# Products by passes, one block of statistics, an adding DMA and a turned state read from PSUM, in the opening of an eight-core graph-network kernel

## The chip, the cores and the metric

The kernel runs on all eight cores of one Trainium2 chip; each core takes its own eighth of the batch and no core talks to another. The metric is device time in microseconds of the slowest core. The kernel before takes 122.32 us (median of three runs, 122.08 to 122.39).

## The reference

32 graphs of 256 nodes with 256 features each are layer-normalised and clipped at zero, go through three steps of a gated graph network with one shared adjacency matrix, and are added to the input:

```python
h = jnp.maximum(_layernorm(x), 0.0)
for _ in range(3):
    a = jnp.einsum('nm,bmd->bnd', adj, h)              # in_mat and out_mat are both adj
    av = jnp.concatenate([a, a], axis=-1)
    z = sigmoid(_lin(av, w3_w, w3_b) + _lin(h, u3_w, u3_b))
    r = sigmoid(_lin(av, w4_w, w4_b) + _lin(h, u3_w, u3_b))
    hv = tanh(_lin(av, w5_w, w5_b) + _lin(r * h, u5_w, u5_b))
    h = (1.0 - z) * h + z * hv
return x + h
```

All data are float32.

## The kernel before, in words

**Tiling.** A core has four graphs in two groups of two (`GROUPS`, `GB`). A group's state is kept twice: natural (nodes on the partitions, `nat`) for the aggregation, and turned (features on the partitions, `hT`) for the products with the weights. A segment `s` is one step of one group, so there are six, `s = 0` and `1` being the first steps of groups 0 and 1. Since both halves of a weight matrix see the same aggregate, they are summed once (`w_sum`); the z product is taken on top of the r product with the difference of `w3` and `w4` (`w_diff`, called W34).

**Precision.** Each float32 operand is split into a high half, rounded by ScalarE, and a low half, the remainder, made by VectorE (DVE). A product is three matmuls, high by high, low by high and high by low, all added in PSUM. `triple` issues the three together.

**Order of the work.** It is written out by hand, one list per engine, with semaphores between the lists. Every engine runs its list strictly in order, so an instruction that waits holds all behind it. TensorE (L429 to L503): 13 warm-up matmuls on ones; turn graph 0 of group 0, aggregate it (`first_aggregate`), six bridge matmuls on ones (L438), its product with `u3` (`first_u3`); the same for graph 1 without the bridge; then r (W4), hv (W5), z (W34) and hv (U5) of segment 0; turn and aggregate group 1; then segments 1 to 5. In those the order is u3, W4, W5, W34, U5, and `r_product` waits for the low half of the aggregate, `a_lo`, once per chunk of 128 features. ScalarE (L592 on) rounds, applies sigmoid and tanh, and normalises group 1. DVE (L779 on) makes statistics, low halves, sums of weights and the state's update. GpSimd raises variances to -1/2 (`inverse_root`, L293). SP issues the loads in the order of L240 to L251 and moves the new natural state through DRAM.

**Names that the change touches.** `split_matrix` makes a weight's low half (`mat_lo`, counted by `mat_ready`); `round_matrix` its high half; `difference` makes `w_diff`; `split_turned` the turned state's low half from `ps_t`; `copy_turned` copies that state from PSUM to `hT`; `make_rh`, `make_delta`, `make_state` read `hT`; `split_a` makes `a_lo`. DVE's list, from group 0's second graph on, runs so up to the bias sums, group 1's statistics and W34:

```python
split_matrix(ADJ)
split_turned(0, 0)
...
sum_halves("w4")
sum_halves("w5")
split_turned(0, 1)
split_matrix(W4)
split_a(0, 0)
split_a(0, 1)
split_matrix(W5)
sum_halves("w3")
difference()
```

Of the kernel before, what the change touches and what calls it, by code (L numbers as in the profile page):

```python
# [8 lines left out]
ALU = mybir.AluOpType  # L9
# [4 lines left out]
P = 128  # L14
# [5 lines left out]
BRIDGE = 6  # L20
# [8 lines left out]
def gnn_kernel(nc, x, adj_t, weights, bias_cols_in, bias_rows_in, out):  # L29
# [21 lines left out]
    with ExitStack() as ctx:  # L51
# [15 lines left out]
        w_nat = {k: sb(f"{k}_nat", [P, 2 * KC, D]) for k in ("w3", "w4", "w5")}  # L67
# [60 lines left out]
        loaded = {k: sem(f"{k}_loaded") for k in ("adj", "u3", "w4", "w5", "w3", "u5", "bias")}  # L128
# [86 lines left out]

        def ps_z_nat(i):

            return ps_t[:, i // 2, (i % 2) * D:(i % 2 + 1) * D]
# [20 lines left out]
        def _(sp):  # L239
# [11 lines left out]
            sp.dma_start(bias_rows[:], bias_rows_in).then_inc(loaded["bias"], 16)  # L251
# [30 lines left out]
        def _(pool):  # L282
# [27 lines left out]
        def _(pe):  # L310
# [27 lines left out]
            def aggregate_group(s):  # L338

                pe.wait_ge(a_split, KC * s)  # L340
                for c in range(KC):
# [3 lines left out]
                    for b in range(GB):  # L345
                        mm = aggregate(s % GROUPS, c, b)
# [11 lines left out]
            def first_aggregate(b):  # L358

                half = slice(b * N, (b + 1) * N)  # L360
                pe.wait_ge(mat_hi_ready, ADJ + 1)
                for m in range(NCH):
                    i = b * NCH + m

                    pe.wait_ge(first_split, i + 1)
                    for c in range(KC):
                        cols = slice(c * P, (c + 1) * P)

                        pe.matmul(ps_a[:, c, half], nat_hi[0][:, i, cols], mat_hi[:, ADJ, m, :],
                                  start=i == 0, stop=False, skip_group_check=True)  # L370
                        pe.matmul(ps_a[:, c, half], nat_lo[0][:, i, cols], mat_hi[:, ADJ, m, :],
                                  start=False, stop=False, skip_group_check=True)
                pe.wait_ge(mat_ready, ADJ + 1)
                for c in range(KC):
                    for m in range(NCH):
# [3 lines left out]
                    if b == GB - 1:  # L379
                        mm.then_inc(agg_done, 1)  # L380
# [544 lines left out]
```

## Time and profile before

| | |
|---|---|
| median of the runs | 122.32 us |
| the profiled execution | 121.99 us, span 120.4 us on its slowest core |
| spans of the eight cores | 120.1 to 120.4 us |
| mean granted TensorE clock | 0.989 to 1.000 |
| TensorE busy | 112.7 us (94% of the span) |
| DVE, ScalarE, GpSimd busy | 82.2, 60.8, 7.4 us |

Times below are microseconds from the first instruction of the slowest core. PE is TensorE, DVE VectorE, ACT ScalarE, POOL GpSimd, SP the engine that issues most DMAs. A row of a timeline is one instruction, or several of one kind in a row (x2): its start, the time to the end of the last, the line of the code, what it writes and reads, and in brackets how long the engine sat idle before it and who ended that. Consecutive instructions of an engine overlap a little, so a busy time is longer than the distance between two starts. `x_in`, `normed`, `nat_hi`, `a_lo` and so on are the program's tile names.

### The profile page before, as it was taken

The page shows a single profiled execution, that of the slowest core. Times are in us where ns is not written, and L with a number is a line of the kernel's source. Part 1 is how long each engine was busy: PE and PEld are TensorE (multiplying, and loading weights), DVE is VectorE, ACT ScalarE, POOL GpSimd, SP SyncE. Part 2 cuts the span into 40 slices and gives each one's busy share as a digit, 9 for nine tenths or more (in the row PEclk, how much of TensorE's full clock was granted, in tenths as well). Part 3 has the DMA queues.
Part 4 walks back from the last instruction along what each step waited for, and adds up shares of the span by engine and source line. Part 5 has one row for each costly group of instructions (what it writes and reads, how often), then busy time and mean ns, then how long its engine had stood idle before and what let it go on. Part 6 is the DMA issues. An engine that isn't in the chain of part 4 may idle for free.

```text
span 120.4 us, 1950 instructions; the slowest of 8 cores (120.1 to 120.4 us)
## 1 busy us (share of the span) xinstructions
PE 112.7 (94%) x587; PEld 95.1 (79%) x587; DVE 82.2 (68%) x150; ACT 60.8 (51%) x100; POOL 7.4 (6%) x16
## 2 busy tenths in 40 slices
PE   4978989999999999999999999999999999999960
PEld 3756977888988888988888978888988889888960
DVE  0468799974999807988419698159787088846672
ACT  3152593599656547166373258272564561176050
POOL 4202000300000000000000000000000000000530
PEclk9999999999999999999999999999999999999997
DMA  2999900000004520025400107300225100255404
GB/s 68 156 276 311 315 10 8 0 3 0 0 0 178 124 52 0 0 87 141 113 7 5 63 29 180 79 0 0 87 101 143 25 0 0 90 144 118 170 21 163
DMA packets 9516, 9.83 MB, mean 82 GB/s; under 512 B 1185, under 2 KB 7073, under 8 KB 9506
## 3 DMA queue, kind: packets, MB, share of 16 engines
q1 hardware_dynamic: 9074, 9.45, 27.3%
q10 hardware_dynamic: 432, 0.26, 0.8%
q8 instruction: 5, 0.08, 0.3%
q14 instruction: 5, 0.04, 0.1%
HBM read 6.04 MB, written 3.67 MB: 81 GB/s over the span
## 4 chain that ended last, share of the span: by engine, by line
PE 82%; DVE 6%; issue 4%; DMA 2%; POOL 1%; ACT 1%; DVEq 1%; ACTq 0%; POOLq 0%
PE ps_r L313 14%; PE ps_r L315 14%; PE ps_r L314 14%; PE ps_h L314 9%; PE ps_h L315 9%; PE ps_h L313 9%; PE ps_a L313 4%; PE ps_a L314 4%; PE ps_a L315 4%; DMA x_in<-dram_x 2%; POOL rstd L296 1%; DVE stats L656 1%; DVE hT_lo L701 1%; DVE normed L681 1%; DVE nat_lo L687 1%
## 5 line engine op out<-in xcount | busy, mean ns | idle before, releaser
L313 PE MATMUL ps_r<-a_hi,mat_hi 128*128 128x512 f32 x48 | 19.1, 398 | 0.0
L315 PE MATMUL ps_r<-a_hi,mat_lo 128*128 128x512 f32 x48 | 19.0, 397 | 0.0
L314 PE MATMUL ps_r<-a_lo,mat_hi 128*128 128x512 f32 x48 | 19.0, 395 | 0.0
L775 DVE TENSOR_TENSOR nat_lo<-moved,nat_hi 128x512 fp32r<-128x512 f32 x8 | 5.2, 688 | 15.7 <-ACT nat_hi L589 15.7
L547 ACT ACTIVATE a_hi<-ps_a 128x512 fp32r<-128x512 f32 x12 | 7.1, 599 | 15.7 <-PE ps_a L315 15.6
L569 ACT ACTIVATE z<-ps_r,bias_z 128x512 f32<-128x512 f32 x12 | 8.2, 689 | 11.6 <-PE ps_r L315 11.6
L313 PE MATMUL ps_r<-hT_hi,mat_hi 128*128 128x512 f32 (+1 forms) x28 | 10.4, 373 | 1.1 <-DVE mat_lo L719 0.5
L313 PE MATMUL ps_a<-mat_hi,nat_hi 128*128 128x256 f32 x40 | 11.4, 284 | 0.0
L315 PE MATMUL ps_a<-mat_hi,nat_lo 128*128 128x256 f32 x40 | 11.3, 281 | 0.0
L314 PE MATMUL ps_a<-mat_lo,nat_hi 128*128 128x256 f32 x40 | 11.2, 281 | 0.0
L555 ACT ACTIVATE r<-ps_r,bias_r 128x512 f32<-128x512 f32 x12 | 8.2, 689 | 6.0 <-PE ps_r L315 6.0
L313 PEld LDWEIGHTS ps_r<-a_hi,mat_hi 128*128 128x128 f32 x48 | 9.0, 188 | 2.3 <-issue 0.3
L315 PEld LDWEIGHTS ps_r<-a_hi,mat_lo 128*128 128x128 f32 x48 | 9.0, 188 | 2.2
L314 PEld LDWEIGHTS ps_r<-a_lo,mat_hi 128*128 128x128 f32 x48 | 9.1, 189 | 2.1
L724 DVE TENSOR_TENSOR a_lo<-ps_a,a_hi 128x512 fp32r<-128x512 f32 x12 | 8.2, 689 | 3.3 <-ACT a_hi L547 3.3
L314 PE MATMUL ps_r<-hT_lo,mat_hi 128*128 128x512 f32 (+1 forms) x28 | 10.1, 362 | 0.0
L315 PE MATMUL ps_r<-hT_hi,mat_lo 128*128 128x512 f32 (+1 forms) x28 | 10.1, 362 | 0.0
L731 DVE TENSOR_TENSOR rh<-r,hT 128x512 f32<-128x512 f32 x12 | 8.1, 690 | 2.9 <-ACT r L555 2.8
L561 ACT ACTIVATE rh_hi<-rh 128x512 fp32r<-128x512 f32 x12 | 7.5, 634 | 2.6 <-DVE rh L731 2.3
L736 DVE TENSOR_TENSOR rh_lo<-rh,rh_hi 128x512 fp32r<-128x512 f32 x12 | 8.1, 690 | 0.8 <-ACT rh_hi L561 0.2
L306 POOL TENSOR_TENSOR kept<-x_in,zh_less_h 128x256 f32<-128x256 f32 x4 | 2.8, 735 | 88.4 <-DVE zh_less_h L863 88.4
L314 PE MATMUL ps_h<-a_lo,mat_hi 128*128 128x512 f32 x20 | 8.0, 398 | 0.0
(114 smaller groups left out, 247.6 us busy)
## 6 DMA issues: line engine op xcount, KB each, us to landing
bounce<-blocks SPq DMA_DIRECT2D x10, 256.0 KB, 2.0
moved<-bounce SPq DMA_DIRECT2D x38, 64.0 KB, 2.3
w_nat<-dram_w SPq DMA_DIRECT2D x3, 512.0 KB, 8.3
u_nat<-dram_u SPq DMA_DIRECT2D x2, 256.0 KB, 7.8
x_in<-dram_x SPq DMA_DIRECT2D x1, 512.0 KB, 9.2
dram_out<-y_out SPq DMA_DIRECT2D x1, 512.0 KB, 3.2
dram_out<-y_out SPq DMA_DIRECT2D x3, 128.0 KB, 2.0
x_in<-dram_x SPq DMA_DIRECT2D x2, 128.0 KB, 2.5
```

The costliest lines, as they stand in the source:

```text
L306: nc.gpsimd.tensor_tensor(kept[:, i], x_in[1][:, i], zh_less_h[:, i], ALU.subtract).then_inc(kept_ready, 1)
L313: pe.matmul(dst, st_hi, mv_hi, start=first, stop=False, skip_group_check=True)
L314: pe.matmul(dst, st_hi, mv_lo, start=False, stop=False, skip_group_check=True)
L315: return pe.matmul(dst, st_lo, mv_hi, start=False, stop=last, skip_group_check=True)
L547: nc.scalar.activation(a_hi[:, c, :], ps_a[:, c, :], ACT.Copy).then_inc(a_hi_ready, 1)
L555: nc.scalar.activation(r[:, o, :], ps_r[:, o, :], ACT.Sigmoid, bias=bias_r[:, o:o + 1]).then_inc(r_ready, 1)
L561: nc.scalar.activation(rh_hi[:, c, :], rh[:, c, :], ACT.Copy).then_inc(rh_hi_ready, 1)
L569: nc.scalar.activation(z[:, o, :], ps_r[:, o, :], ACT.Sigmoid, bias=bias_z[:, o:o + 1]).then_inc(z_ready, 1)
L724: nc.vector.tensor_tensor(a_lo[:, c, :], ps_a[:, c, :], bits(a_hi[:, c, :]), ALU.subtract).then_inc(a_split, 1)
L731: nc.vector.tensor_tensor(rh[:, c, :], r[:, c, :], hT[q][:, c, :], ALU.mult).then_inc(rh_ready, 1)
L736: nc.vector.tensor_tensor(rh_lo[:, c, :], rh[:, c, :], bits(rh_hi[:, c, :]), ALU.subtract).then_inc(rh_split, 1)
L775: nc.vector.tensor_tensor(chunk(nat_lo[q], k), moved_chunk(q, k), chunk(bits(nat_hi[q][:]), k), ALU.subtract).then_inc(nat_split, 1)
```

## The change

- TensorE's opening runs by passes: for each product all high-by-high matmuls first, then those with the second kind of half, then the third (`one_pass`, `by_pass`). The count of matmuls is the same, but each pass waits only for the halves that it reads. The bridge matmuls are gone.
- `w3` is loaded as two halves: the first by SP ahead of `w5`, the second by a DMA from GpSimd that adds to the first in memory.
- DVE's list is reordered: group 1's four statistics stand in one block ahead of the difference and W5's low half; `split_turned(0, 0)` stands behind group 0's second statistics; `bias_row` stands last before segment 1.
- Group 1 is rounded and split one graph at a time. Its turned state is rounded by ScalarE ahead of `make_hv(0)` and split by DVE ahead of the first `delta`. It is not copied; in segment 1 the three operations that read it take it from PSUM with the clip at zero fused in, `delta` with its sign turned.

The diff, cut to its core:

```diff
             sp.dma_start(w_nat["w4"][:], weights["w4"]).then_inc(loaded["w4"], 16)
+            sp.dma_start(w_sum["w3"][:], weights["w3"][:, 0:KC]).then_inc(loaded["w3"], 16)
             sp.dma_start(w_nat["w5"][:], weights["w5"]).then_inc(loaded["w5"], 16)
-            sp.dma_start(bias_cols[:], bias_cols_in).then_inc(loaded["bias"], 16)
-            sp.dma_start(w_nat["w3"][:], weights["w3"]).then_inc(loaded["w3"], 16)
+            sp.dma_start(bias_cols[:], bias_cols_in).then_inc(loaded["cols"], 16)
...
             for b in range(GB):
                 inverse_root(0, batch(b), b + 1)
+            pool.wait_ge(loaded["w3"], 16)
+            pool.dma_start(w_sum["w3"][:], weights["w3"][:, KC:2 * KC], accum_op=ALU.add).then_inc(w_summed["w3"], 16)
             inverse_root(1, slice(0, RB), GB + 1)
...
             def first_aggregate(b):
...
+                pe.wait_ge(first_hi_ready, (b + 1) * NCH)
+                one_pass(nat_hi, mat_hi, True, False)
+                pe.wait_ge(first_split, (b + 1) * NCH)
+                one_pass(nat_lo, mat_hi, False, False)
                 pe.wait_ge(mat_ready, ADJ + 1)
...
+                one_pass(nat_hi, mat_lo, False, b == GB - 1)
...
+                pe.wait_ge(hT_hi_ready, b + 1)
+                pe.wait_ge(mat_hi_ready, U3 + 1)
+                one_pass(mat_hi, hT_hi, True)
                 pe.wait_ge(hT_split, b + 1)
+                one_pass(mat_hi, hT_lo, False)
+                pe.wait_ge(mat_ready, U3 + 1)
+                one_pass(mat_lo, hT_hi, False)
+
+            def by_pass(dst, mat, mv_hi, mv_lo, hi_ready, lo_ready, first, done):
...
+                pe.wait_ge(mat_hi_ready, mat + 1)
+                for k in range(KC):
+                    for o in range(KC):
+                        hi_ready(o, k)
+                        one(o, k, mat_hi, mv_hi, first and k == 0, False)
+                pe.wait_ge(mat_ready, mat + 1)
                 for o in range(KC):
...
+                        one(o, k, mat_lo, mv_hi, False, False)
+                for o in range(KC):
+                    for k in range(KC):
+                        lo_ready(k)
+                        mm = one(o, k, mat_hi, mv_lo, False, not first and k == KC - 1)
...
             first_aggregate(0)
-            for _ in range(BRIDGE):
-                pe.matmul(ps_h[:, 0, :], ones[:, 0:P], ones[:], start=True, stop=True, skip_group_check=True)
-            pe.wait_ge(mat_ready, U3 + 1)
...
-            r_product(0)
-            pe.wait_ge(mat_ready, W5 + 1)
-            hv_products(0, W5)
...
+            by_pass(ps_r, W4, a_hi, a_lo, lambda o, k: pe.wait_ge(a_hi_ready, k + 1),
+                    lambda k: pe.wait_ge(a_split, k + 1), False, r_pre_done)
+            by_pass(ps_h, W5, a_hi, a_lo, lambda o, k: None, lambda k: None, True, None)
+            by_pass(ps_r, W34, a_hi, a_lo, lambda o, k: pe.wait_ge(r_ready, o + 1), lambda k: None, False, z_pre_done)
+            by_pass(ps_h, U5, rh_hi, rh_lo, lambda o, k: pe.wait_ge(rh_hi_ready, k + 1),
+                    lambda k: pe.wait_ge(rh_split, k + 1), False, hv_pre_done)
...
             make_z(0)
+            round_turned(1, range(GB))
             make_hv(0)
 
             for s in range(1, SEGS):
-                if s == 1:
-                    round_turned(1, range(GB))
                 round_a(s)
                 if s == 1:
-                    copy_turned(1)
...
+                    if s == 1:
+
+                        nc.vector.scalar_tensor_tensor(out=by_batch(rh, c), in0=ps_turned_chunk(c), scalar=0.0,
+                                                       in1=by_batch(r, c), op0=ALU.max,
+                                                       op1=ALU.mult).then_inc(rh_ready, 1)
...
             split_matrix(ADJ)
-            split_turned(0, 0)
             dve.wait_ge(x0_loaded[2], 16)
             statistics(0, batch(1))
             mean_variance(0, batch(1), 3)
             variance_eps(0, batch(1), 2)
+            split_turned(0, 0)
             split_matrix(U3)
...
             sum_halves("w4")
-            sum_halves("w5")
             split_turned(0, 1)
             split_matrix(W4)
             split_a(0, 0)
             split_a(0, 1)
-            split_matrix(W5)
-            sum_halves("w3")
-            difference()
-
-            dve.wait_ge(loaded["bias"], 16 * 2)
+            sum_halves("w5")
+
+            dve.wait_ge(loaded["cols"], 16)
...
             dve.wait_ge(x1_loaded, 16)
-            statistics(1, batch(0))
+            statistics(1, slice(0, RB))
+            mean_variance(1, slice(0, RB), 4)
+            variance_eps(1, slice(0, RB), 3)
+            difference()
+            split_matrix(W5)
+            make_rh(0)
+            negate_mean()
             split_matrix(W34)
...
             split_matrix(U5)
             split_rh(0)
+            for b in range(GB):
+                split_second(b)
+            for b in range(GB):
+                split_turned(1, b)
+            dve.wait_ge(loaded["rows"], 16)
             nc.vector.tensor_tensor(bias_row[:], bias_rows[:, 0], bias_rows[:, 1], ALU.add).then_inc(bias_row_ready, 1)
-            split_second()
...
                 make_zdelta(s - 1, 0)
-                if s == 1:
-                    for b in range(GB):
-                        split_turned(1, b)
                 make_delta(s - 1, 1)
```

## Rows read from the trace of the kernel before

**Rows 1.** The page's chain that ended last, share of the span by engine.

```profile
PE 82%; DVE 6%; issue 4%; DMA 2%; POOL 1%; ACT 1%; DVEq 1%; ACTq 0%; POOLq 0%
```

**Rows 2.** TensorE's timeline, 10 to 18 us: start, us, instruction, count [idle <-releaser].

```profile
11.98 0.35 PE L313 MATMUL ps_r<-hT_hi,mat_hi 128*128 128x256 f32 x1 [0.50 <-DVE mat_lo L719]
...
13.47 0.60 PE L354 MATMUL ps_t<-ident,normed 128*128 128x128 f32 x4
...
16.13 0.36 PE L313 MATMUL ps_r<-hT_hi,mat_hi 128*128 128x256 f32 x1 [0.48 <-DVE hT_lo L701]
...
17.64 0.39 PE L313 MATMUL ps_r<-a_hi,mat_hi 128*128 128x512 f32 x1
```

**Rows 3.** VectorE's timeline, 25 to 37 us, same columns.

```profile
25.83 0.41 DVE L821 TENSOR_TENSOR bias_row<-bias_rows 1x256 f32<-1x256 f32 x1
...
29.92 0.69 DVE L742 TENSOR_TENSOR delta<-hv,hT 128x512 f32<-128x512 f32 x1 [0.51 <-ACT hv L575]
...
31.32 1.28 DVE L701 SCALAR_TENSOR_TENSOR hT_lo<-ps_t,hT_hi 128x512 fp32r<-128x512 f32 x2
32.52 0.68 DVE L742 TENSOR_TENSOR delta<-hv,hT 128x512 f32<-128x512 f32 x1
...
36.12 0.69 DVE L724 TENSOR_TENSOR a_lo<-ps_a,a_hi 128x512 fp32r<-128x512 f32 x1
```

**Rows 4.** VectorE's timeline, 10 to 16 us.

```profile
10.93 0.17 DVE L667 TENSOR_SCALAR var_eps<-mean_var 128x2 f32<-128x2 f32 x1
11.03 0.69 DVE L719 TENSOR_TENSOR mat_lo<-u_nat,mat_hi 128x512 fp32r<-128x512 f32 x1
12.39 0.74 DVE L681 TENSOR_SCALAR normed<-x_in,mean_var,rstd 128x256 f32<-128x256 f32 x2 [0.67 <-POOL rstd L296]
...
14.10 1.29 DVE L707 TENSOR_TENSOR w_sum<-w_nat 128x512 f32<-128x512 f32 x2
```

**Rows 5.** GpSimd's timeline, the roots of group 0.

```profile
5.31 0.71 POOL L296 TENSOR_TENSOR rstd<-var_eps,neg_half 128x2 f32<-128x2 f32 x1 [2.83 <-DVE var_eps L667]
11.24 1.04 POOL L296 TENSOR_TENSOR rstd<-var_eps,neg_half 128x2 f32<-128x2 f32 x1 [5.23 <-DVE var_eps L667]
```

**Rows 6.** ScalarE's timeline, the rounding of W4.

```profile
14.88 0.63 ACT L511 ACTIVATE mat_hi<-w_sum 128x512 fp32r<-128x512 f32 x1
```

**Rows 7.** VectorE's timeline, 16 to 24 us.

```profile
16.50 1.28 DVE L724 TENSOR_TENSOR a_lo<-ps_a,a_hi 128x512 fp32r<-128x512 f32 x2
...
19.77 0.15 DVE L808 TENSOR_TENSOR bias_z<-bias_cols 128x2 f32<-128x2 f32 x1
...
21.29 0.75 DVE L656 BATCH_NORM_STATS2 stats<-x_in 128x6 f32<-128x256 f32 x2
...
22.63 0.17 DVE L667 TENSOR_SCALAR var_eps<-mean_var 128x4 f32<-128x4 f32 x1
```

**Rows 8.** TensorE's timeline, 23 to 38 us.

```profile
23.25 0.40 PE L313 MATMUL ps_r<-a_hi,mat_hi 128*128 128x512 f32 x1
...
28.88 1.03 PE L354 MATMUL ps_t<-ident,normed 128*128 128x128 f32 x8
...
37.16 0.40 PE L313 MATMUL ps_r<-a_hi,mat_hi 128*128 128x512 f32 x1
```

**Rows 9.** The page's GB/s in 40 slices; DMA issues: count, KB, us to landing.

```profile
GB/s 68 156 276 311 315 10 8 0 3 0 0 0 178 124 52 0 0 87 141 113 7 5 63 29 180 79 0 0 87 101 143 25 0 0 90 144 118 170 21 163
...
bounce<-blocks SPq DMA_DIRECT2D x10, 256.0 KB, 2.0
...
x_in<-dram_x SPq DMA_DIRECT2D x1, 512.0 KB, 9.2
```

**Rows 10.** ScalarE's timeline, 29 to 32 us.

```profile
29.12 1.27 ACT L575 ACTIVATE hv<-ps_h,bias_h 128x512 f32<-128x512 f32 x2
30.27 1.10 ACT L536 ACTIVATE hT_hi<-ps_t 128x512 fp32r<-128x512 f32 x2
```

**Rows 11.** The warm-up line L431: ns min/median/max of one, first and last start.

```profile
L431 PE MATMUL ps_h<-ones x13: 395/628/766, 1.7 to 6.7; 128*128 128x512 f32 x13
```

More of the change, by code:

```diff
@@ L127, in gnn_kernel @@
         x1_loaded = sem("x1_loaded")
-        loaded = {k: sem(f"{k}_loaded") for k in ("adj", "u3", "w4", "w5", "w3", "u5", "bias")}
+        loaded = {k: sem(f"{k}_loaded") for k in ("adj", "u3", "w4", "w5", "w3", "u5", "cols", "rows")}
         ident_zero = sem("ident_zero")
@@ L360, in first_aggregate @@
                 half = slice(b * N, (b + 1) * N)
-                pe.wait_ge(mat_hi_ready, ADJ + 1)
[L362 to L372, printed above, removed]
@@ L373, in first_aggregate, with one_pass @@
-                pe.wait_ge(mat_ready, ADJ + 1)
-                for c in range(KC):
-                    for m in range(NCH):
-                        mm = pe.matmul(ps_a[:, c, half], nat_hi[0][:, b * NCH + m, c * P:(c + 1) * P],
-                                       mat_lo[:, ADJ, m, :], start=False, stop=b == GB - 1 and m == NCH - 1,
-                                       skip_group_check=True)
-                    if b == GB - 1:
-                        mm.then_inc(agg_done, 1)
+                def one_pass(nat, mat, first, stop):
+                    for c in range(KC):
+                        for m in range(NCH):
+                            mm = pe.matmul(ps_a[:, c, half], nat[0][:, b * NCH + m, c * P:(c + 1) * P],
+                                           mat[:, ADJ, m, :], start=first and b == 0 and m == 0,
+                                           stop=stop and m == NCH - 1, skip_group_check=True)
+                        if stop:
+                            mm.then_inc(agg_done, 1)
@@ L382, in first_u3, with one_pass @@
+                pe.wait_ge(mat_hi_ready, ADJ + 1)
+                pe.wait_ge(first_hi_ready, (b + 1) * NCH)
+                one_pass(nat_hi, mat_hi, True, False)
+                pe.wait_ge(first_split, (b + 1) * NCH)
+                one_pass(nat_lo, mat_hi, False, False)
+                pe.wait_ge(mat_ready, ADJ + 1)
+                one_pass(nat_hi, mat_lo, False, b == GB - 1)
             def first_u3(b):
                 half = slice(b * N, (b + 1) * N)
-                pe.wait_ge(hT_split, b + 1)
+                def one_pass(mat, turned_state, first):
+                    for o in range(KC):
+                        for k in range(KC):
+                            pe.matmul(ps_r[:, o, half], mat[:, U3, k, o * P:(o + 1) * P],
+                                      turned_state[0][:, k, half], start=first and b == 0 and k == 0,
+                                      stop=False, skip_group_check=True)
@@ L386, in first_u3 @@
                 for o in range(KC):
-                    cols = slice(o * P, (o + 1) * P)
                     for k in range(KC):
-                        triple(ps_r[:, o, half], mat_hi[:, U3, k, cols], mat_lo[:, U3, k, cols],
-                               hT_hi[0][:, k, half], hT_lo[0][:, k, half], b == 0 and k == 0, False)
+                        one(o, k, mat_lo, mv_hi, False, False)
+                for o in range(KC):
+                    for k in range(KC):
+                        lo_ready(k)
+                        mm = one(o, k, mat_hi, mv_lo, False, not first and k == KC - 1)
+                    if done is not None:
+                        mm.then_inc(done, 1)
@@ L710, in difference @@
             def difference():
[L711 removed]
+                dve.wait_ge(w_summed["w3"], 16)
                 dve.wait_ge(w_summed["w4"], 1)
```

80 lines of the change are left out of this document (45 added, 35 removed).

## The prediction

> **What bounds the kernel now.** I read the page's chain of waits first [rows 1]: TensorE holds 82% of the span, so from some point on nothing but matmuls counts. Then I looked for the places where TensorE still waits. Its timeline shows them all in the first 17 us: before the first product with `u3` (0.50 us, for the low half of that matrix) and before the second one (0.48 us, for the turned state's low half) [rows 2]. From the first W4 matmul at 17.64 us to the end there is no gap worth a name. So the change can win only ahead of 17.64 us, and it loses whatever new wait it makes behind that point; nothing later can give a loss back. Third, I read VectorE's and ScalarE's timelines up to 38 us as a list of due times. Every DVE instruction on 128x512 holds the engine 0.60 us (the second `delta` starts 1.20 us after a pair of `hT_lo`) and ends 0.69 us after its start [rows 3].
>
> **The change, part by part.** All instants are in the profiled core's time.
>
> *First 18 us.* `split_turned(0,0)`, one 128x512 instruction, goes from ahead of group 0's second statistics to behind them. So `var_eps` starts 0.60 us earlier (10.93 becomes 10.33) and ends at 10.50; GpSimd's root then runs from 10.64 to 11.68 at the 1.04 us that it took [rows 4, 5]. DVE has by then done `hT_lo` and `u3`'s low half (same place as before, 11.03), so normalising starts at 11.79, not 12.39: 0.60 earlier [rows 4]. If the root takes the 0.71 us of its first call, the start is about 11.7; one more lengthening of 0.33 us makes it 12.1 [rows 5]. The products by passes let TensorE work on high halves while low halves are made; the six bridge matmuls go. They cost nothing today, since TensorE waits behind them anyway. The second turn can start 0.09 us after normalising ends at 12.53, at 12.62 rather than 13.47. From it to W4 the old kernel takes 4.17 us, 0.48 of them the wait for `hT_lo` [rows 2]; with high halves first that wait is covered, so 12.62 + 3.69 = 16.31 is when W4 starts: 1.33 us earlier.
>
> *What is late next: W5's low half.* In the new order DVE does, after `a_lo`, the sum of `w5`, three bias sums, all four statistics of group 1, their aggregation, `var_eps`, the difference, and only then W5's low half, which TensorE now wants after four matmuls of W5. Counted out: the `w5` sum no longer stands before `split_turned`, so the `w4` sum starts at 14.10 - 0.60 = 13.50 and ends at 14.19 [rows 4]. ScalarE rounds W4 from 0.09 us later (it did so at 14.88, 0.09 after the old sum's end) for 0.63 us, to 14.91 [rows 6]. W4's low half starts on DVE at 15.02, the two `a_lo` at 15.62, and they hold it to 16.82. The `w5` sum takes it to 17.42, the biases (0.07 us apart) to 17.63. From two statistics to `var_eps` took 22.63 - 21.29 = 1.34 us, and two more statistics are 0.73: 19.70. `var_eps` +0.10, difference +0.60: W5's low half starts at 20.40 and ends at 21.09 [rows 4, 7]. A matmul whose weights come from a DVE result starts 0.26 us after it (mat_lo from 11.03 ends 11.72, matmul at 11.98) [rows 2, 4]: 21.35. TensorE would have come for it at 16.31 + 12 x 0.2346 + 4 x 0.2346 = 20.06 (24 matmuls took 28.88 - 23.25 = 5.63 us [rows 8]). So 1.3 us of wait appears where there was none. Eight matmuls remain of W5: 21.35 + 1.88 = 23.23, against 23.25 for W34 today. The head's whole gain is given back. W34 and U5 then run as before (their low halves follow W5's at 0.6 us steps, behind `rh`), and group 1's turn starts at T = 28.86 against 28.88: **-0.02 us**, between -0.3 (a quick root and shorter latencies) and +0.3 (a slow root).
>
> *Loads and the accumulating DMA.* `w3` comes in two halves, the second added in memory by a DMA from GpSimd; DVE loses one 0.60 us sum. The loads all run dry at about 15 us (slices of 3 us: 315 GB/s, then 10) [rows 9]; `w5` now has 256 KB more ahead of it, about 0.8 us at that rate, and is wanted at 16.8, x1 at 17.6: hidden. No row shows an accumulating DMA, nor one from GpSimd. It can be issued at 11.8, behind the second root, and is wanted at 19.80. Of the transfers shown, 2.0 us is the quickest and 9.2 the slowest to land [rows 9]: 13.8 to 21.0, so from nothing to +1.2 us. A gain below nothing is not possible, since DVE stands at 19.80 by its own work. I take landing after the loads have drained, near 17, so no cost. The Trainium skill, "DMA: Bandwidth & Descriptors", section "Anatomy of one DMA — SWDGE (gpsimd) path", fits 2.0 us plus bytes over 436 GB/s; an estimate from it for 256 KB is 2.6 us, landing at 14.4, with the same sum.
>
> *Group 1's turned state.* It is no longer copied (ScalarE loses two 0.55 us activations off the path), but read from PSUM by three kinds of fused operation. `hT_lo` is such an operation now and takes 1.28 for two, as plain ones do [rows 3]: 0, within 0.05 us each. Statistics, normalising and rounding of group 1 in halves end near 26.8 us, ahead of T. What costs is the order. ScalarE now rounds group 1's turned state *before* group 0's `hv`, and DVE splits it before the first `delta`. Four transposes end 0.60 us after they start [rows 2], so ScalarE starts at T + 0.70; two roundings hold it 1.08 (the pair of 30.27 ended 1.10 after it began), so `hv` starts at T + 1.78, not T + 0.24 as today (29.12) [rows 10]. DVE runs the two splits from T + 1.41 (0.60 + 0.11 behind ScalarE) to T + 2.61, then `bias_row`, which was early before (0.41 us, at 25.83) and now stands here, to T + 3.02, then the first `delta`, whose `hv` has ended by then (two take 1.27). Today it starts at 29.92 = T + 1.04, and from the second `delta` (32.52) to the end of the second `a_lo` (36.12 + 0.69) are 4.29 us; between the two `delta`s lie 1.40 us without the two splits. New: 3.02 + 1.40 + 4.29 = T + 8.71, against T + 7.93 [rows 3]. TensorE takes the second `a_lo` at 37.16 = T + 8.28 today [rows 8]; with 0.1 to 0.26 us of latency it now does at T + 8.9: **+0.6 us**, between +0.2 and +0.8.
>
> *Sum.* -0.02 + 0.6 = +0.55 us on the profiled execution's 121.99 (span 120.4 and 1.6 around it), 122.5. The median of the runs, 122.32, lies 0.33 above that execution; carried over, **122.9 us**.
>
> **Rivals.**
> 1. *The second `a_lo` is in time.* Speaking for it: TensorE reaches that stage with a few tenths of slack. Against: DVE does the same instructions plus `bias_row` from a start 0.37 us later. It decides if the second `a_lo` ends before T + 8.1. Then 122.3.
> 2. *Faster: DVE delivers W5's low half before TensorE wants it.* One place (the block of statistics), price up to 1.3 us, deciding point: W5's split ends before 20.4, and the total turns faster even with the +0.6. For: `w3`'s sum is gone, and in the old order TensorE never waited for this half. Against: the statistics block stands ahead of it in an in-order engine, and no row shows these instructions running quicker. All of it: 122.9 - 1.2 = 121.7.
> 3. *The accumulating DMA lands late.* `difference`, W34 and W5's half all queue behind its wait on DVE, and TensorE behind these. Past 19.8 each us costs a us; at the slowest row, 21.0, 124.1.
> 4. *GpSimd cannot write the DMA's descriptors beside a busy DVE.* GpSimd's root took 0.71 us beside an idle DVE and 1.04 beside a busy one [rows 5], so the two do touch. If the issue is held until DVE itself stops at the wait at 19.8, landing comes 2.0 us later, and the time is 124.9. By the Trainium skill, "SBUF — State Buffer", section "SBUF: two separate sides", DVE operations that use both ports lock GpSimd out of descriptor writing. Against it here: 256 elements cost DVE 0.37 us in normalising and in statistics alike [rows 4, 7], so neither shows a doubled rate.
> 5. *TensorE's clock falls.* Without the bridge it idles in pieces between 9.8 and 12.6 us. A warm-up matmul took up to 766 ns early and 395 late [rows 11], 1.2 against 2.4 GHz. If the second batch's matmuls ran at half rate (12 of them take 1.51 us from 16.13 on [rows 2]), its aggregation alone would push `a_lo`, and with it DVE's chain, by 1.5 us: 124.4.
>
> **How the numbers follow.** My forecast 0.42, its own range 122.5 to 123.2; rival 1 0.20; rival 2 0.16; rival 3 0.09; rival 4 0.05; rival 5 0.08. Of my forecast three parts in ten of the whole lie above 122.69 and 0.12 below. A measurement of this kernel tells 0.3% (0.37 us) from no change. Slower: 0.30 + 0.09 + 0.05 + 0.08 = 0.52. Same: 0.12 + 0.15 of rival 1 + 0.03 of rival 2 = 0.30. Faster: 0.05 + 0.13 = 0.18. The range 121.8 to 124.0 leaves out rival 4, most of rival 5 and the fast end of rival 2, together under 0.2.
>
> **What would show it.** In the changed kernel's trace: W4 at about 16.3 us; a wait of about 1.3 us on TensorE inside W5 put down to W5's `mat_lo`; W34 at 23.2; group 1's turn near 28.9; two waits for `a_lo` in the second segment, and its second half of W4 near 37.8. Wrong it is if DVE's `w_diff` waits for the DMA, if W5 runs without a gap, if the second W4 half comes at 37.2 or before, or if matmuls between 10 and 16 us take twice their time.

## The result and the profile after

The changed kernel takes 123.08 us (median; 122.62 to 125.08) against 122.32 of the kernel before, measured beside it. The ratio is 1.0057, with a 95% interval of 1.0036 to 1.0078: slower by 0.44 to 0.95 us. The slowest execution, 125.08 us, in which one core took 123.2 us at a mean clock of 0.978, is left out of the ratio, and such executions of all ratios and medians below. In a second comparison the change gave 1.0043 (1.0022 to 1.0063). The profiled execution took 122.62 us with a span of 120.8, against 121.99 and 120.4.

The page's chain that ended last, and TensorE's waits (engine, tile, line, releaser: us in total, times, longest), in the changed kernel:

```profile
PE 70%; DVE 10%; issue 6%; DMA 5%; ACT 3%; POOL 1%; POOLq 1%; DVEq 1%; ACTq 0%
```

```profile
PE ps_h L413 <- DVE mat_lo L752: 1.2, 1, 1.2
...
PE ps_r L397 <- DVE hT_lo L734: 0.7, 1, 0.7
PE ps_r L322 <- DVE a_lo L757: 0.4, 2, 0.2
```

TensorE held 82% of the chain before [rows 1] and holds 70% now: the chain runs through VectorE and ScalarE for longer. The waits say where. The two that the prediction feared are both there, one of 1.2 us inside W5 and a pair of 0.4 us for `a_lo`. TensorE's timeline gives their instants (start, us, instruction, count [idle <-releaser]):

```profile
12.63 0.60 PE L365 MATMUL ps_t<-ident,normed 128*128 128x128 f32 x4
...
16.21 1.10 PE L413 MATMUL ps_r<-a_hi,mat_hi 128*128 128x512 f32 x4
...
21.27 1.18 PE L413 MATMUL ps_h<-a_hi,mat_lo 128*128 128x512 f32 x4 [1.16 <-DVE mat_lo L752]
...
23.23 1.10 PE L413 MATMUL ps_r<-a_hi,mat_hi 128*128 128x512 f32 x4
...
28.85 1.03 PE L365 MATMUL ps_t<-ident,normed 128*128 128x128 f32 x8
...
35.80 0.47 PE L322 MATMUL ps_r<-a_hi,mat_hi 128*128 128x512 f32 x1 [0.24 <-DVE a_lo L757]
...
37.60 0.47 PE L322 MATMUL ps_r<-a_hi,mat_hi 128*128 128x512 f32 x1 [0.16 <-DVE a_lo L757]
```

W4 starts 1.43 us earlier than in [rows 2], the wait inside W5 takes 1.16 us of that back, W34 starts at 23.23 against 23.25 [rows 8], and group 1's turn at 28.85 against 28.88. Behind the turn the second half of W4 comes at T + 8.75, where it came at T + 8.28. VectorE's timeline shows why, the answers to [rows 3, 4, 7]:

```profile
10.53 0.17 DVE L700 TENSOR_SCALAR var_eps<-mean_var 128x2 f32<-128x2 f32 x1
...
17.67 1.40 DVE L689 BATCH_NORM_STATS2 stats<-x_in 128x6 f32<-128x256 f32 x4
...
19.83 0.69 DVE L746 TENSOR_TENSOR w_diff<-w_sum 128x512 f32<-128x512 f32 x1
20.44 0.69 DVE L752 TENSOR_TENSOR mat_lo<-w_sum,mat_hi 128x512 fp32r<-128x512 f32 x1
...
31.45 0.40 DVE L876 TENSOR_TENSOR bias_row<-bias_rows 1x256 f32<-1x256 f32 x1
31.78 0.67 DVE L788 TENSOR_TENSOR delta<-hv,hT 128x512 f32<-128x512 f32 x1
...
36.77 0.68 DVE L757 TENSOR_TENSOR a_lo<-ps_a,a_hi 128x512 fp32r<-128x512 f32 x1
```

W5's low half stands behind the statistics and the difference, at 20.44. The first `delta` starts at T + 2.93 (it was T + 1.04), behind the turned state's split and `bias_row`, and the second `a_lo` ends at T + 8.60. On ScalarE group 1's rounding goes ahead of `hv`, as [rows 10] shows it the other way round:

```profile
29.55 1.08 ACT L570 ACTIVATE hT_hi<-ps_t 128x512 fp32r<-128x512 f32 x2 [1.92 <-PE ps_t L365]
30.52 1.27 ACT L609 ACTIVATE hv<-ps_h,bias_h 128x512 f32<-128x512 f32 x2
```

GpSimd's timeline, and the line of the DMA issues for the adding DMA (count, KB, us from issue to landing):

```profile
10.85 0.70 POOL L303 TENSOR_TENSOR rstd<-var_eps,neg_half 128x2 f32<-128x2 f32 x1 [3.94 <-DVE var_eps L700]
12.32 1.04 POOL L309 DMA_DIRECT2D w_sum<-dram_w  x1 [0.77 <-DMA w_sum<-dram_w]
```

```profile
w_sum<-dram_w POOLq DMA_DIRECT2D x1, 256.0 KB, 4.3
```

The root took 0.70 us, not the 1.04 of [rows 5]. The DMA was issued at 12.32 and landed at 16.6; VectorE's `w_diff` at 19.83 did not wait for it.

**One core is not enough.** The slowest core of this execution had its first root at 6.20 us, that of [rows 5] at 5.31; the roots of the eight cores start between 5.12 and 6.20 here and between 5.30 and 5.51 before. They differ with the loads of `x0`, and in other executions of unchanged loads too (5.21 to 6.93 in one below). The kernel before was not undisturbed either: on its profiled core the first aggregation waits 0.86 us for a low half, behind a late load of the adjacency matrix, where core 0 waits 0.27. [rows 2] start behind it:

```profile
8.41 0.36 PE L369 MATMUL ps_a<-mat_hi,nat_hi 128*128 128x256 f32 x1 [0.86 <-DVE nat_lo L687]
```

So I cut every profiled execution into stretches that each core measures from its own first root: root to T; T to the first W5 matmul of the second segment; from there to the end of the span. With the median of eight cores (and the least for the first stretch), the median core span over all comparable runs, and the time that lies outside the slowest core's span:

| kernel | root to T: least, median | T to W5 | W5 to end | core span | outside | ratio to before (95%) |
|---|---|---|---|---|---|---|
| before | 22.87, 23.25 | 9.67 | 81.90 | 120.2 | 1.64 | 1 |
| changed | 22.65, 22.67 | 10.22 | 81.75 | 120.4 | 1.86 | 1.0057 (1.0036-1.0078) |
| after_again | 22.65, 22.65 | 10.23 | 81.71 | 120.4 | 1.84 | 1.0043 (1.0022-1.0063) |
| copied | 22.64, 22.70 | 10.22 | 81.69 | 120.4 | 1.85 | 1.0047 (1.0019-1.0075) |
| after_76 | 22.65, 22.79 | 10.22 | 81.78 | 120.4 | 1.86 | 1.0021 (1.0000-1.0043) |
| w5_early | 21.26, 21.36 | 10.24 | 81.89 | 119.5 | 1.86 | 0.9979 (0.9956-1.0002) |
| hv_first | 22.65, 22.70 | 9.36 | 81.73 | 119.6 | 1.85 | 0.9978 (0.9949-1.0007) |
| both_orders | 21.25, 21.39 | 10.46 | 81.69 | 119.3 | 1.87 | 0.9954 (0.9937-0.9972) |
| best_76 | 21.65, 21.66 | 10.06 | 81.74 | 119.2 | 1.84 | 0.9939 (0.9916-0.9962) |
| passes_only | 22.40, 22.58 | 10.15 | 81.81 | 120.3 | 1.64 | 1.0003 (0.9981-1.0026) |
| passes_bridge | 22.37, 22.45 | 10.17 | 81.84 | 120.3 | 1.59 | 1.0003 (0.9989-1.0016) |
| pool_sum | 22.85, 23.77 | 10.22 | 81.78 | 121.5 | 1.87 | 1.0121 (1.0090-1.0152) |
| sem_split | 22.87, 23.02 | 9.68 | 81.80 | 120.2 | 1.75 | 0.9995 (0.9976-1.0014) |
| w3_ahead | 22.88, 23.62 | 9.68 | 81.96 | 121.0 | 1.64 | 1.0058 (1.0018-1.0097) |

The changed kernel's account is then: -0.22 us up to T on undisturbed cores, +0.55 behind it, -0.15 from W5 on, where the kernels of the table lie between 81.69 and 81.96, and +0.2 outside the span. The first three make the +0.2 of the median core span. The slowest core, which sets the time, is 0.35 us longer (means of the second comparison, 120.81 and 121.16 us), and with the 0.2 outside that is 0.55, inside both measured intervals.

### The profile page after: what moved, and what is told of

It is laid out like the page before. It is cut to its first block, busy times and chain, and to the rows that moved or that the text cites. A ratio compares the mean times of both kernels' runs of the same rounds, so it can differ in the third digit from the quotient of the medians.

```text
span 120.8 us, 1964 instructions; the slowest of 8 cores (120.2 to 120.8 us)
## 1 busy us (share of the span) xinstructions
PE 111.6 (92%) x581; PEld 93.5 (77%) x581; DVE 81.6 (68%) x150; ACT 60.0 (50%) x99; POOL 8.2 (7%) x17
## 4 chain that ended last, share of the span: by engine, by line
PE 70%; DVE 10%; issue 6%; DMA 5%; ACT 3%; POOL 1%; POOLq 1%; DVEq 1%; ACTq 0%
PE ps_r L322 10%; PE ps_r L323 9%; PE ps_r L324 9%; PE ps_h L324 6%; PE ps_h L323 6%; PE ps_h L322 6%; PE ps_r L413 4%; PE ps_h L413 4%; PE ps_a L323 3%; PE ps_a L324 3%; PE ps_a L322 3%; DMA x_in<-dram_x 3%; DMA moved<-bounce 2%; PE ps_r L397 2%; ACT r L589 2%
## 5 line engine op out<-in xcount | busy, mean ns | idle before, releaser
L322 PE MATMUL ps_r<-a_hi,mat_hi 128*128 128x512 f32 x40 | 16.0, 400 | 0.4 <-DVE a_lo L757 0.4
L323 PE MATMUL ps_r<-a_lo,mat_hi 128*128 128x512 f32 x40 | 15.8, 396 | 0.0
L324 PE MATMUL ps_r<-a_hi,mat_lo 128*128 128x512 f32 x40 | 15.8, 396 | 0.0
L322 PEld LDWEIGHTS ps_r<-a_hi,mat_hi 128*128 128x128 f32 x40 | 7.5, 188 | 2.9 <-issue 1.2
L324 PEld LDWEIGHTS ps_r<-a_hi,mat_lo 128*128 128x128 f32 x40 | 7.5, 188 | 1.9
L323 PEld LDWEIGHTS ps_r<-a_lo,mat_hi 128*128 128x128 f32 x40 | 7.5, 188 | 1.7
L323 PE MATMUL ps_r<-hT_lo,mat_hi 128*128 128x512 f32 x20 | 7.9, 397 | 0.0
L322 PE MATMUL ps_r<-hT_hi,mat_hi 128*128 128x512 f32 x20 | 7.9, 396 | 0.0
L324 PE MATMUL ps_r<-hT_hi,mat_lo 128*128 128x512 f32 x20 | 7.9, 395 | 0.0
L609 ACT ACTIVATE hv<-ps_h,bias_h 128x512 f32<-128x512 f32 x10 | 6.7, 686 | 2.0 <-PE ps_h L324 2.0
```

Of the source, the lines that this page charges most:

```text
L322: pe.matmul(dst, st_hi, mv_hi, start=first, stop=False, skip_group_check=True)
L323: pe.matmul(dst, st_hi, mv_lo, start=False, stop=False, skip_group_check=True)
L324: return pe.matmul(dst, st_lo, mv_hi, start=False, stop=last, skip_group_check=True)
L609: nc.scalar.activation(hv[:, o, :], ps_h[:, o, :], ACT.Tanh, bias=bias_h[:, o:o + 1]).then_inc(hv_ready, 1)
```

## The experiments

All against the kernel before on the same chip. "Changed" means one edit to the changed kernel, "before" one to the kernel before; every kernel computes all of the reference.

**1. The block of statistics (w5_early).**

```
+            difference()
+            split_matrix(W5)
             dve.wait_ge(x1_loaded, 16)
             statistics(1, slice(0, RB))
             mean_variance(1, slice(0, RB), 4)
             variance_eps(1, slice(0, RB), 3)
-            difference()
-            split_matrix(W5)
+            split_matrix(W34)
             make_rh(0)
             negate_mean()
-            split_matrix(W34)
             split_matrix(U5)
```

> The changed kernel, with VectorE's difference and W5's low half put ahead of group 1's statistics and W34's low half ahead of make_rh(0). Theory A (the opening's gain is given back because W5's low half stands behind the statistics): the wait of 1.16 us inside W5 goes, W34 begins near 22 us instead of 23.2, group 1's turn near 27.5 instead of 28.85, the two waits for a_lo in the second segment stay, and the time falls by about 1.3 us from 123.1 to 121.8, below the 122.3 of the kernel before. Theory B (the loss is not in this order but spread: a later start by the loads, the adding DMA, the clock): W5's wait may go but another takes its place before group 1's turn, and the time stays at 123.0 to 123.1.

The wait inside W5 is gone and T comes 1.39 us earlier after the first root (21.26 against 22.65). So the prediction's step on W5's low half holds: the statistics ahead of W5's low half cost what the head had won. The median core span falls by only 0.9 us. Part of the difference is on VectorE of the cores whose adding DMA is late; its timeline on core 7:

```profile
18.01 0.69 DVE L746 TENSOR_TENSOR w_diff<-w_sum 128x512 f32<-128x512 f32 x1 [0.86 <-DMA w_sum<-dram_w]
```

There the transfer, no longer hidden by the statistics, holds `w_diff`, and the first `a_lo` of the second segment is waited for 0.95 us rather than 0.24 (T to W5 is 10.92 on the worst core).

**2. The order behind T (hv_first).** ScalarE's and VectorE's lists; `bias_row` also goes ahead of group 1's `split_second`.

```
             make_z(0)
-            round_turned(1, range(GB))
             make_hv(0)
+            round_turned(1, range(GB))
...
-            for b in range(GB):
-                split_turned(1, b)
...
                 make_zdelta(s - 1, 0)
+                if s == 1:
+                    for b in range(GB):
+                        split_turned(1, b)
                 make_delta(s - 1, 1)
```

> The changed kernel, with ScalarE's hv of segment 0 again ahead of the rounding of group 1's turned state, VectorE's split of that state again between the first zdelta and the second delta, and bias_row ahead of split_second. Theory A (this order costs 0.4 to 0.6 us in the second segment): both a_lo waits (0.24 and 0.16 us idle, 0.7 us of distance with the restarts) go, a wait of about 0.1 us at the first u3 matmul of segment 1 comes back, the second half of W4 begins 8.3 us behind group 1's turn instead of 8.75, and the time falls by 0.45 us to 122.65. Theory B (loss spread): 123.0 to 123.1.

It gave more than was expected: T to W5 is 9.36, 0.86 less than in the changed kernel, and the core span 0.85 less. VectorE's timeline on the slowest core, where T is 29.50:

```profile
30.08 0.69 DVE L788 TENSOR_TENSOR delta<-hv,hT 128x512 f32<-128x512 f32 x1 [2.16 <-ACT hv L609]
...
36.28 0.68 DVE L757 TENSOR_TENSOR a_lo<-ps_a,a_hi 128x512 fp32r<-128x512 f32 x1
```

The second `a_lo` starts at T + 6.78; it was T + 7.92 in the changed kernel and T + 7.24 before. Behind T, TensorE waits nowhere up to W5: 3.74 us to the first product with `u3` and 24 matmuls of 0.2346 us make 9.37. Why the expectation, a return to 9.67, was too small, TensorE's timeline of the kernel before shows:

```profile
32.51 0.28 PE L315 MATMUL ps_a<-mat_hi,nat_lo 128*128 128x256 f32 x1
32.87 0.47 PE L313 MATMUL ps_r<-hT_hi,mat_hi 128*128 128x512 f32 x1
```

From start to start lie 0.36 us, where its neighbours lie 0.12 apart, and no wait is printed. That is a hidden stop of 0.24 us, and 0.07 more at the matmul behind it. T to the first `u3` matmul is 3.97 to 3.99 on every core before and 3.74 to 3.76 in hv_first, where the low half of the turned state ends at T + 3.27 instead of T + 3.72.

**3. Both orders.** Edits 1 and 2 together.

> The edits of the two runs before it together. Theory A: the gains add, since one lies ahead of group 1's turn and the other behind it: 123.1 - 1.3 - 0.45 = 121.3, with group 1's turn near 27.5 and the second half of W4 near 35.8. Theory C (with TensorE earlier, the next thing on VectorE or ScalarE is late: group 1's normalising or its low halves): the turn of group 1 waits and the time is about 122. Theory B: 123.0.

The gains don't add. T to W5 is 10.46, because a new wait stands at the first `u3` matmul of the second segment, 0.53 to 1.21 us for `hT_lo`. From the first root to that W5 the median of the eight cores is 31.92 us; with edit 1 alone 31.77, with edit 2 alone 32.05, in the changed kernel 32.89. Once W5's wait is gone, the order behind T changes little but the tile that TensorE waits for. Both together give 0.9954 all the same, and 0.9937 to 0.9972 excludes no change.

**4 and 5. The products by passes alone.** The kernel before with `first_aggregate`, `first_u3` and `by_pass` of the changed one (passes_only), and the same with the six bridge matmuls left in (passes_bridge).

```
-            pe.wait_ge(mat_ready, W4 + 1)
-            r_product(0)
+            by_pass(ps_r, W4, a_hi, a_lo, ...)
...
```

> The kernel before, with the products by passes in the opening and without the six bridge matmuls, and nothing else of the change. Theory A (the passes are worth something by themselves; TensorE starts on high halves, and W5's, W34's and U5's low halves are early in the old order): W4 begins near 17.1 us instead of 17.64, no new wait behind it, and the time is 0.5 us below the kernel before: 121.8. Rival (without the bridge TensorE's clock falls between 10 and 16 us, or passes are slower per matmul): matmuls of 256 columns at 0.23 us instead of 0.12 in that stretch, time 122.3 or above.

> The run passes_only with the six bridge matmuls put back between the first aggregation and its u3 product. In passes_only two of eight cores show the granted clock at half from about 15 to 18.5 us, which put their group 1's turn at 30.1 to 30.4 us in place of about 28. Theory E (the bridge keeps the clock up): no core falls to half clock before 100 us, group 1's turn is at 22.4 to 22.9 us behind the first root on every core, and the time is 0.2 to 0.3 us below the kernel before: about 122.2 on the last chip's scale (122.5 for the kernel before). Rival (the fall comes from the late start of a core's loads alone, bridge or not): the low clock stays in about one core in eight, and the time is that of the kernel before.

Both missed: 1.0003 twice. The 0.5 us is won up to T (22.40 and 22.37 against 22.87) and given back at the next step. TensorE's timeline of passes_bridge on core 4:

```profile
28.18 1.03 PE L354 MATMUL ps_t<-ident,normed 128*128 128x128 f32 x8
29.44 0.36 PE L313 MATMUL ps_a<-mat_hi,nat_hi 128*128 128x256 f32 x1 [0.23 <-DVE nat_lo L720]
```

Group 1's aggregation starts at T + 1.26, not T + 0.79, since its low half is late: 0.47 us. It depends on ScalarE's normalising and rounding, and those on VectorE, neither of which the passes moved. In the changed kernel that work is done in halves and earlier, and T to the aggregation is 0.79.

Without the bridge there was a second loss. On cores 3 and 7 of the profiled execution the granted clock fell to half. Core 3's first turn and its stretch at the low clock, then the same of core 0 (stretches: us, PE busy, PEld, DVE, ACT, POOL, PEclk, DMA share, GB/s):

```profile
8.30 0.74 PE L354 MATMUL ps_t<-ident,normed 128*128 128x128 f32 x4 [1.90 <-DVE normed L705]
15.00:18.50 3.50, 3.50 (x19) 3.50 (x18) 3.34 (x7) 2.47 (x6) 0.00 (x0) 0.51 0.08 29
```

```profile
7.58 0.73 PE L354 MATMUL ps_t<-ident,normed 128*128 128x128 f32 x4 [0.71 <-DVE normed L705]
15.00:18.50 3.50, 3.35 (x24) 2.99 (x23) 3.50 (x6) 3.10 (x6) 0.00 (x0) 1.00 0.07 25
```

PEclk 0.51 is the lower level, 1.2 GHz. All eight cores pause twice later on, before the third pass of the first product with `u3` (0.68 to 0.87 us) and before the second turn (0.36 to 0.37). What sets cores 3 and 7 apart is the pause ahead of their first turn, 1.90 and 1.77 us behind late loads, where the others had at most 0.84; no run varies that pause by itself. The low stretch made T come 23.48 us after the root instead of 22.40. At W5 0.3 of this is left (32.85 and 32.82 from the root, 32.55 on undisturbed cores), since these two cores no longer wait for group 1's low half. That is the prediction's rival 5, in a kernel that differs from the changed one in other steps. Its sign, a mean clock under 0.9885, shows on 12 of 96 cores of passes_only and on none of 96 of passes_bridge. In the changed kernel it shows on 2 of 152, one core each of two executions whose traces were not kept, and in w5_early and copied, which share its opening, on 5 of 96 each; it doesn't say where in the span the clock fell. So the passes alone are worth nothing here, with a bridge or without.

**6. The changed kernel again (after_again).** No edit.

> The changed kernel itself once more, beside the kernel before on one chip, to split its loss in three: median span over all cores, the slowest of eight cores against that median, and the time outside the span. So far the changed kernel shows 1.86 us between the slowest span and the time and the kernels without the adding DMA 1.64. Theory A: the span itself carries the loss of 0.4 to 0.5 us that was forecast, the ratio is 1.004 to 1.006. Theory D (a fixed cost of the GpSimd DMA queue, outside the span): 0.2 us of the loss comes back here as 1.86 against 1.64, and the median core span is only 0.2 us above that of the kernel before.

It repeats: 1.0043, and every stretch of the table within 0.04 us.

**7. GpSimd adds the halves (pool_sum).** `w3` is loaded whole.

```
-            pool.dma_start(w_sum["w3"][:], weights["w3"][:, KC:2 * KC], accum_op=ALU.add).then_inc(w_summed["w3"], 16)
+            nc.gpsimd.tensor_tensor(w_sum["w3"][:], w_nat["w3"][:, 0:KC], w_nat["w3"][:, KC:2 * KC],
+                                    ALU.add).then_inc(w_summed["w3"], 1)
```

> The changed kernel with w3 loaded whole by SP and its halves summed by one GpSimd instruction in place of the adding DMA; VectorE's list is the same. Theory D: the time outside the span falls from 1.86 to 1.64 us, the spans stay, and the time falls by 0.2 us (123.1 to 122.9, on the first chip's scale). Theory A alone (the adding DMA costs nothing): no change, 123.1. Against both: if GpSimd's sum takes so long that VectorE's difference waits for it at 19.8 us, the span grows.

The time outside the span stays at 1.87, so the DMA queue isn't its cause. But the kernel is 1.2% slower, and the median first stretch 1.1 us longer. On core 0 GpSimd and VectorE show:

```profile
12.30 1.31 POOL L309 TENSOR_TENSOR w_sum<-w_nat 128x512 f32<-128x512 f32 x1 [0.53 <-DMA w_nat<-dram_w]
```

```profile
12.07 1.69 DVE L715 TENSOR_SCALAR normed<-x_in,mean_var,rstd 128x256 f32<-128x256 f32 x2
13.69 0.41 DVE L721 SCALAR_TENSOR_TENSOR nat_lo<-normed,nat_hi 128x256 fp32r<-128x256 f32 x1
```

Normalising, 0.73 us elsewhere, took 1.69 when GpSimd's addition started inside it. On core 6, where the addition started inside the second of the two normalisings, these ran at 0.73 and `nat_lo` behind them took 1.47 instead of 0.76; on core 5, where it started behind both, neither was slow, W4's low half took 0.88 instead of 0.69, and the first stretch is the 22.85 of the table. On core 7 it started with W4's low half, which took 1.80. The Trainium skill, "SBUF — State Buffer", section "SBUF: two separate sides", says that VectorE and GpSimd share a pair of ports which one instruction takes as an exclusive lock; these rows agree, about 1 us of VectorE's time for a 1.3 us addition. The DMA in the changed kernel was issued by GpSimd for 1.04 us from 12.32 while `nat_lo` ran at its usual 0.76. On cores where the issue ran beside normalising, the pair took at most 0.86 instead of 0.73 (core 6 of w5_early): a price of about 0.1 us.

**8. Reads from PSUM by fused operations (copied).** The copy on ScalarE and the plain operations come back; the order stays.

```
                 round_a(s)
                 if s == 1:
+                    copy_turned(1)
```

> The changed kernel with group 1's turned state copied by ScalarE again and read from SBUF by plain operations in segment 1, all else as changed. Theory A (the fused reads cost and bring nothing): the time stays within 0.1 us of the changed kernel, the two a_lo waits keep their 0.24 and 0.16 us. Rival (the copy was in somebody's way, or reading PSUM is dearer for VectorE): more than 0.2 us apart, either way.

All stretches are those of the changed kernel within 0.06 us. The fused reads neither cost nor bring anything that these runs show.

**9 to 11. The 0.2 us outside the span.** Three candidates, each by itself: one more semaphore in the kernel before (sem_split: `bias` becomes `cols` and `rows`), one less in the changed kernel (after_76: `hT_copied` goes), and the load of `w3` ahead of `w5` in the kernel before (w3_ahead).

> The kernel before, with the one semaphore that the two bias loads share split into two, as the change also does; DVE waits for both at the same place, so no work moves. The time outside the slowest span is 1.84 to 1.87 us in every kernel built from the changed one, also in the one without an adding DMA, and 1.59 to 1.64 in every one built from the kernel before. Theory F (the 0.22 us go with one more semaphore, 77 in place of 76): outside the span 1.85, span as before, time +0.2 us. Rival (they go with the order of the loads or with GpSimd's wait for w3): 1.64, time unchanged.

> The changed kernel without the semaphore hT_copied, for which nothing waits: 76 semaphores as in the kernel before, all work unchanged. Theory F: outside the span 1.64 instead of 1.85, the time 0.2 us below the changed kernel (ratio to the kernel before about 1.003 instead of 1.0043 to 1.0057). Rival: 1.85, no change.

> The kernel before with one edit: the load of w3 (whole, 512 KB) is issued ahead of w5's and the bias columns' instead of behind them, as its low half is in the changed kernel. No part of the computation changes. In the runs so far the kernel before spends 1.64 us outside its slowest core's span and the changed kernel 1.85 us, with the adding DMA and without it, and with one semaphore less. Theory G (the order of the loads makes the time outside the span): it rises here to about 1.85 us, and the time by 0.2 us, to 122.6 against 122.4. Theory H (the order of the loads has no part in it): the time outside stays at 1.64 us. By either theory the median core span stays near 120.2 us: w5 comes some 1.6 us later and is read by VectorE at 14.7 us at the earliest; if it isn't there by then, a wait for it on VectorE's w5 sum shows, of at most 1 us, and it is hidden up to W5's first matmul.

None accounts for it: 1.75, 1.86 and 1.64 us outside the span. The semaphore in the kernel before does move it, by 0.11 us, half of what is sought (1.73 to 1.82 in every execution compared, against 1.57 to 1.69 beside it); taking one from the changed kernel gives nothing back. In w3_ahead the core span itself grows, by 0.4 us against its own comparison (121.0 and 120.6), since the sum of `w5`, which in that order stands ahead of a turned state's split, waits for its load, 0.45 us on the slowest core and 1.60 on core 5. In the changed kernel that sum stands later, so the same order of loads costs it nothing.

**12. A version that beats both (best_76).** W5's low half between the two halves of group 1's statistics, W34's between the two `rh`, edit 2, three bridge matmuls inside the first product with `u3`, the unused semaphore gone.

```
+            statistics(1, batch(0))
+            split_matrix(W5)
+            statistics(1, batch(1))
...
+            make_rh(0, (0,))
             split_matrix(W34)
+            make_rh(0, (1,))
```

> The changed kernel with three edits: W5's low half stands between the two halves of group 1's statistics and W34's between the two rh, hv of segment 0 stands ahead of group 1's turned state as in hv_first, and three bridge matmuls stand in the wait inside the first u3 product; hT_copied is dropped. Theory A: the wait inside W5 (1.16 us) and both a_lo waits go and neither the adding DMA (landing near 17, wanted near 20) nor group 1's rounding comes late, so group 1's turn is near 27.3 us and the median core span falls by 1.35 + 0.85 = 2.2 us from 120.4 to 118.2, time about 120.7 or below. Theory C (as in both_orders, the turned state's low half is late at the first u3 matmul of segment 1): a wait of 0.5 to 1.2 us there, median span near 119.3, time 121.6. The bridge should leave no core at half clock.

0.9939 (0.9916 to 0.9962), 121.65 us against 122.55 beside it. The wait inside W5 is gone, no core of the profiled execution is at half clock (0.992 to 1.000), and the adding DMA is covered again. What is left is one stop of 0.46 to 0.48 us at the second segment's first `u3` matmul, so T to W5 is 10.06, not 9.36. ScalarE's timeline on core 3 names the bound (T is 27.94):

```profile
24.03 1.08 ACT L559 ACTIVATE normed<-x_in,neg_mean_rstd,rstd 128x256 f32<-128x256 f32 x2
...
26.91 0.63 ACT L565 ACTIVATE nat_hi<-normed 128x512 fp32r<-128x512 f32 x1
27.45 1.25 ACT L606 ACTIVATE z<-ps_r,bias_z 128x512 f32<-128x512 f32 x2
28.58 1.27 ACT L612 ACTIVATE hv<-ps_h,bias_h 128x512 f32<-128x512 f32 x2
29.72 1.10 ACT L573 ACTIVATE hT_hi<-ps_t 128x512 fp32r<-128x512 f32 x2
```

It works without a pause from 24.03 to 30.8. Normalising group 1 there puts `z`, `hv` and the turned state behind each other, and an earlier T no longer helps. On all sixteen cores of best_76 and both_orders W5 follows the start of this normalising by 13.96 to 13.99 us, whether T comes 21.25 us after the root, as on core 4 of both_orders, or 22.58, as on core 5 of best_76.

## Why the prediction came out as it did

The forecast, 122.9 us and slower, stands beside 123.08 and 123.02, and its likeliest case is the one that happened. That it lies so near is in part luck: the term up to T came out 0.2 us too high and 0.2 us outside the span were missing, and these two cancel.

- **The head (1.33 us won).** W4 at 16.21, forecast 16.31. On this core two differences meet: its loads came later, `var_eps` at 10.53 instead of 10.33, and the steps behind it were 0.3 shorter than forecast. From the core's own first root, on undisturbed cores, W4 came 1.62 us earlier (10.02 and 11.64). `var_eps` gained the 0.60 that was forecast and normalising 0.75, not 0.60: the root took 0.70 us, not 1.04, but VectorE's own list is done only 0.15 before the slow root would have let it go on. From normalising to W4 it took 4.37 us, forecast 4.52.
- **W5's low half (a new wait of 1.3 us).** Right in place, and near in size: it starts at 20.44 for 20.40, TensorE stops for 1.16 us, W34 is at 23.23 for 23.23. w5_early took it away and T came 1.39 us earlier.
- **The net of the two (-0.02 us on T, bounds -0.3 to +0.3).** This term was mis-sized. From the core's own first root it is -0.22. Of the 0.2 us between, 0.15 are the quick root, which the prediction had as a bound and didn't take; the rest is about the shorter start behind W5's low half (0.83 us from its start to the matmul, forecast 0.95), less a slower restart. It can't be read from the two slowest cores, whose T agree to 0.03 only because the one had its first root 0.89 us later and the other lost 0.7 us to its late load (23.57 us from root to T, 22.87 on undisturbed cores).
- **The adding DMA (no cost).** Right: landed at 16.6, forecast near 17, wanted at 19.83, though it was issued at 12.32 and not 11.8, as GpSimd first waited 0.77 us for the load of the other half. The rule of the Trainium skill, "DMA: Bandwidth & Descriptors", section "Anatomy of one DMA — SWDGE (gpsimd) path", made an estimate of 2.6 us; the row says 4.3, beside other loads (4.5 to 5.2 on the other cores). In w5_early, wanted at 17.1 us on core 7, it did cost up to 0.86 us.
- **Fused reads (0).** Right, as far as copied can tell.
- **The order behind T (+0.6 us, bounds 0.2 to 0.8).** The place and the size were right: 10.22 to 10.23 from T to W5 on every core of the five kernels that keep this order and the block, against 9.67, so 0.55. One sentence of the first part was wrong: that TensorE has no gap worth a name behind 17.64 us. It had the hidden stop at T + 3.74, 0.31 us in all (9.67 against the 9.36 of hv_first). The change removes it and pays 0.86 for the two waits for `a_lo` (10.22 - 9.36).
- **What the prediction lacked.** The 0.2 us outside the span. It is in every kernel made from the changed one, whether the DMA adds or GpSimd does, with the copy or without, with one semaphore less, in every order of the lists. It is in none made from the kernel before with the passes or with the other order of loads (1.59 to 1.64); one more semaphore there made half the difference, 1.75. Its cause stays open. The sum kept the 1.6 of the kernel before without a reason. GpSimd's wait for `w3`'s load and the rounding of group 1 in halves are among what these runs left unvaried.

Of the rivals, 1 falls (the second `a_lo` ends at T + 8.60, the point was 8.1) and 2 falls (W5's split ends at 21.1, the point was 20.4). 3 has its mechanism only where the statistics no longer hide the transfer. 4 falls: the issue ran at 12.32 beside a busy VectorE. Its ground needs mending, though: the prediction took equal times per element as a sign that normalising doesn't meet GpSimd, and pool_sum shows that it does. 5 did not happen in the two profiled executions of this kernel (0.991 to 1.000), but did in passes_only, with both of its signs: idle pieces ahead and matmuls at twice their time.

## What to carry to other kernels

A gain at the head of a list is worth only what the next due time leaves of it: here each of the first three, W5's low half, group 1's low half and ScalarE's chain, took back 0.5 to 1.4 us. So price a reordering by stretches measured on each core from its own start, not by the slowest core's instants, and read start-to-start distances of equal instructions, since a stop of 0.24 us may be printed as no wait at all. Where two engines serve one chain, first place the work that isn't yet due (statistics, `bias_row`, a turned state) behind what the busiest engine wants next.

## What the hardware showed that was not expected

- GpSimd's addition of 128x512 stopped VectorE's normalising (0.73 to 1.69 us) or a split (0.76 to 1.47, 0.69 to 1.80), whichever it fell into; issuing a DMA for 1.04 us cost at most about 0.1 us (0.73 to 0.86).
- GpSimd's second root took 0.70 us where it started beside VectorE's `hT_lo`, which reads PSUM and one tile of SBUF, and 1.04 in the kernel before, where it started beside a `mat_lo`, which reads two tiles of SBUF [rows 4, 5]. In w3_ahead, which has the lists of the kernel before, it took 0.70 on core 5, where it started at 10.98 with VectorE idle and the `mat_lo` followed at 11.12. So what VectorE did when the root started goes with its time, not the kernel. That this is again the shared pair of ports fits, and was not tested.
- The granted clock fell to 0.51 for 3.5 us on the two cores of passes_only that had stood idle for 1.90 and 1.77 us ahead of their first turn, and stayed at 1.00 on the six with at most 0.84; the later pauses were alike.
- Some 0.2 us of device time lie outside every core's span in one family of kernels and not in the other.
